# Windowed attention block on one core: q copied ahead of the turned probabilities, v and the second linear map swapped, v spread in half steps, the variance in three parts

## What was changed

On ScalarE, q is copied ahead of the odd quarters' turned probabilities, and v ahead of the exponential of its half; on TensorE q is projected ahead of turning the odd quarter, and the projection of v and the second linear map change places. VectorE spreads v of two quarters with each instruction (512 elements where there were 256, four instructions where there were eight) into a tile twice as wide; the residual additions go behind the normalisation (and, in the second half, behind the scaling of the hidden layer). The layer norm's variance is laid out as 108 x 12 where it was 81 x 16. SyncE's queue loads the residual ahead of the canvas and puts v of the first half ahead of both; GpSimd's addition of b2 waits for the second half's scores where it waited for their maximum.

```diff
--- before.py
+++ after.py
@@ -28,6 +28,7 @@
     ECOLS = PAIRS * 2 * HEADS * 2 * NT
     TCOLS = 288
     HCOLS = 4 * PX
+    PARTS, PART = 3, 108
     NWIN = 128
     FEAT = NT * NWIN
     HALF = NT * C * NWIN
@@ -66,7 +67,7 @@
         kmask = [sb(f"kmask{j}", HEADS * QCOLS) for j in range(2)]
         vnat = [sb(f"vnat{j}", 8 * C) for j in range(2)]
         vc = [sb(f"vc{q}", 4 * IMGS * HD) for q in range(2)]
-        vd = [sb(f"vd{n}", 16 * C) for n in range(2)]
+        vd = [sb(f"vd{n}", 32 * C) for n in range(2)]
         prob = [sb(f"prob{j}", ECOLS) for j in range(2)]
         top = [sb(f"top{j}", ECOLS // NT) for j in range(2)]
         total = [sb(f"total{j}", ECOLS // NT) for j in range(2)]
@@ -78,9 +79,9 @@
         hid_sq = sb("hid_sq", HCOLS)
         hid_sc = sb("hid_sc", HCOLS)
         act_hid = sb("act_hid", HCOLS)
-        ln_var = sb("ln_var", IMGS)
-        ln_rstd = sb("ln_rstd", IMGS)
-        ln_wide = sb("ln_wide", IMGS * HID)
+        ln_var = sb("ln_var", PARTS * 4)
+        ln_rstd = sb("ln_rstd", PARTS * 4)
+        ln_wide = sb("ln_wide", PARTS * P)
 
         ident = sb("ident", P)
         minus_half = sb("minus_half", IMGS)
@@ -126,7 +127,7 @@
         k_in = [[sem(f"k_in{j}{q}") for q in range(2)] for j in range(2)]
         v_put = [[sem(f"v_put{j}{q}") for q in range(2)] for j in range(2)]
         v_in = [[sem(f"v_in{g}{q}") for q in range(2)] for g in range(2)]
-        v_wide = [sem(f"v_wide{r}") for r in range(4)]
+        v_wide = [sem(f"v_wide{j}") for j in range(2)]
         o_put = [[sem(f"o_put{h}{q}") for q in range(2)] for h in range(2)]
         o_in = sem("o_in")
         x_turned = [sem(f"x_turned{j}") for j in range(2)]
@@ -266,7 +267,7 @@
             def get_v(i, par):
                 q = (par - LAG_SCORE) % 2
                 put = landed(i, par, LAG_SCORE) if isinstance(i, int) else landed(i + 1024, par, LAG_SCORE) - 8192
-                after(sp, v_wide[3], steps(i, par, LAG_SCORE, 2))
+                after(sp, v_wide[1], steps(i, par, LAG_SCORE, 2))
                 for j in range(2):
                     sp.wait_ge(v_put[j][q], put)
                 for g in range(2):
@@ -287,16 +288,16 @@
             def iteration(i, par):
                 if runs(i, par, LAG_SCORE):
                     get_v(i, par)
+                if runs(i, par, -1):
+                    load_x(i, par, -1)
+                if runs(i, par, LAG_PROJ):
+                    put_v(i, par, 0)
+                if runs(i, par, LAG_HID):
+                    load_res(i, par, LAG_HID)
                 if runs(i, par, LAG_AV + 1):
                     get_o(i, par, LAG_AV + 1)
-                if runs(i, par, -1):
-                    load_x(i, par, -1)
-                if runs(i, par, LAG_HID):
-                    load_res(i, par, LAG_HID)
                 if runs(i, par, LAG_PROJ):
-                    put_v(i, par, 0)
                     mask_k(i, par, 0)
-                if runs(i, par, LAG_PROJ):
                     put_v(i, par, 1)
                     mask_k(i, par, 1)
                 if runs(i, par, LAG_OUT):
@@ -343,14 +344,14 @@
 
             def pixel_rstd(i, par):
                 pool.wait_ge(ln_var_ready, steps(i, par, LAG_HID))
-                nc.gpsimd.tensor_tensor(ln_rstd[0:PX, :], ln_var[0:PX, :], minus_half[0:PX, :],
+                nc.gpsimd.tensor_tensor(ln_rstd[0:PART, :], ln_var[0:PART, :], minus_half[0:PART, 0:PARTS * 4],
                                         ALU.pow).then_inc(ln_rstd_ready, 1)
 
             def add_b2(i, par):
                 q = (par - LAG_HID) % 2
 
                 if runs(i, par, LAG_SCORE):
-                    pool.wait_ge(maxed[1], steps(i, par, LAG_SCORE))
+                    pool.wait_ge(scored[1], steps(i, par, LAG_SCORE))
                 pool.wait_ge(xres_in[q], landed(i, par, LAG_HID, 2))
                 xr = view(xres[q], 0, PX, 0, (C, IMGS), (1, C))
                 nc.gpsimd.tensor_tensor(xr, xr, view(b2_row, 0, PX, 0, (0, IMGS), (1, C)), ALU.add).then_inc(biased, 1)
@@ -436,8 +437,8 @@
             def widen_rstd(i, par):
                 act.wait_ge(ln_rstd_ready, steps(i, par, LAG_HID))
                 after(act, ln_spread, steps(i, par, LAG_HID, 1))
-                nc.scalar.activation(view(ln_wide, 0, PX, 0, (HID, IMGS), (1, HID)),
-                                     view(ln_rstd, 0, PX, 0, (1, IMGS), (0, HID)), ACT.Copy).then_inc(ln_wide_ready, 1)
+                nc.scalar.activation(view(ln_wide, 0, PART, 0, (HID, PARTS * 4), (1, HID)),
+                                     view(ln_rstd, 0, PART, 0, (1, PARTS * 4), (0, HID)), ACT.Copy).then_inc(ln_wide_ready, 1)
 
             def gelu(i, par):
                 act.wait_ge(ln_scaled, steps(i, par, LAG_OUT))
@@ -456,29 +457,35 @@
                     gelu(i, par)
                 if runs(i, par, LAG_HID):
                     copy_hid(i, par)
+                if runs(i, par, LAG_PROJ):
+                    copy_v(i, par, 0)
                 if runs(i, par, LAG_SCORE):
                     exponential(i, par, 0)
                 if runs(i, par, LAG_AV):
                     copy_av(i, par, LAG_AV, 0)
+                if runs(i, par, LAG_PROJ):
+                    copy_q(i, par, 0)
+                if runs(i, par, LAG_AV):
                     copy_w(i, par, 1)
                 if runs(i, par, LAG_PROJ):
-                    copy_q(i, par, 0)
-                    copy_v(i, par, 0)
                     copy_k(i, par, 0)
                 if runs(i, par, LAG_AV):
                     copy_av(i, par, LAG_AV, 1)
                     copy_w(i, par, 2)
                     put_o(i, par, LAG_AV, 0)
+                if runs(i, par, LAG_PROJ):
+                    copy_v(i, par, 1)
                 if runs(i, par, LAG_SCORE):
                     exponential(i, par, 1)
                 if runs(i, par, LAG_HID):
                     widen_rstd(i, par)
                 if runs(i, par, LAG_AV):
                     copy_av(i, par, LAG_AV, 2)
+                if runs(i, par, LAG_PROJ):
+                    copy_q(i, par, 1)
+                if runs(i, par, LAG_AV):
                     copy_w(i, par, 3)
                 if runs(i, par, LAG_PROJ):
-                    copy_q(i, par, 1)
-                    copy_v(i, par, 1)
                     copy_k(i, par, 1)
 
             whole(act, iteration)
@@ -573,20 +580,20 @@
 
             def pixel_var(i, par):
                 dve.wait_ge(var_done, steps(i, par, LAG_HID))
-                nc.vector.tensor_scalar(ln_var[0:PX, :], ps[0:PX, VAR_AT:VAR_AT + IMGS], 1e-5, None,
+                nc.vector.tensor_scalar(ln_var[0:PART, :], ps[0:PART, VAR_AT:VAR_AT + PARTS * 4], 1e-5, None,
                                         ALU.add).then_inc(ln_var_ready, 1)
 
-            def widen_v(i, par, lag, r):
+            def widen_v(i, par, lag, j):
                 q = (par - lag) % 2
-                if r == 0:
+                if j == 0:
                     for g in range(2):
                         dve.wait_ge(v_in[g][q], landed(i, par, lag, HEADS))
-                after(dve, av_done[(r + 2) % 4], steps(i, par, lag, 1 if r < 2 else 0))
+                after(dve, av_done[2 * j + 1], steps(i, par, lag, 1))
                 for h in range(HEADS):
-                    ins = nc.vector.tensor_scalar(view(vd[r % 2], 0, P, h * HD, (4 * C, 4), (C, 4), (1, HD)),
-                                                  view(vc[q], 0, P, r * 4 * HD, (IMGS * HD, 4), (HD, 4), (1, HD)),
+                    ins = nc.vector.tensor_scalar(view(vd[j], 0, P, h * HD, (8 * C, 4), (C, 8), (1, HD)),
+                                                  view(vc[q], 0, P, j * 8 * HD, (IMGS * HD, 4), (HD, 8), (1, HD)),
                                                   head_mask[:, h:h + 1], None, ALU.mult)
-                ins.then_inc(v_wide[r], 1)
+                ins.then_inc(v_wide[j], 1)
 
             def scale_hid(i, par):
                 dve.wait_ge(ln_spread, steps(i, par, LAG_HID))
@@ -608,26 +615,19 @@
                     shift(i, par, 0)
                 if runs(i, par, 0):
                     group_stats(i, par, 0)
-                if runs(i, par, LAG_OUT):
-                    add_y(i, par, 0)
-                if runs(i, par, LAG_AV):
-                    widen_v(i, par, LAG_AV, 2)
-                if runs(i, par, 0):
                     group_var(i, par, 0)
                 if runs(i, par, LAG_SCORE):
                     invert(i, par, 0)
                 if runs(i, par, 0):
                     normalise(i, par, 0)
+                if runs(i, par, LAG_OUT):
+                    add_y(i, par, 0)
                 if runs(i, par, LAG_HID):
                     pixel_var(i, par)
-                if runs(i, par, LAG_AV):
-                    widen_v(i, par, LAG_AV, 3)
                 if runs(i, par, LAG_SCORE):
                     shift(i, par, 1)
                 if runs(i, par, 0):
                     group_stats(i, par, 1)
```

(43 more changed lines are left out.)

## What the kernel has to compute

```python
def block(x):                                  # x: 8192 images, 9 x 9 pixels, 64 channels, fp32
    xn = group_norm(x, groups=32)              # groups of two channels, over all pixels of an image
    qkv = xn @ w_qkv.T                         # 192 outputs
    win = qkv[:, 3x3 windows, stride 2, 4x4 grid]          # 16 windows of 9 pixels
    q, k, v = heads(win)                       # 4 heads of 16
    attn = softmax(q @ k.T * 16 ** -0.5 + bias)            # 9 x 9 per window and head
    out = attn @ v
    canvas = overlapping windows added back onto the 9 x 9 pixels
    h = layer_norm(canvas @ w1.T + b1, 32 channels) * ln_g + ln_b
    return x + gelu(h) @ w2.T + b2             # exact gelu
```

## Baseline

| what | value |
|---|---|
| time, median of 3 | 10611.32 us (10609.73 to 10613.62) |
| profiled execution, its own time | 10615.5 us |
| profiled execution, span | 10613.7 us |
| TensorE matmul busy | 9851.4 us, 93% |
| TensorE weight load busy | 7766.3 us, 73% |
| VectorE busy | 9393.3 us, 89% |
| ScalarE busy | 7707.5 us, 73% |
| GpSimd busy | 5163.2 us, 49% |
| granted TensorE clock | 0.998 of full |
| DMA | 1744.99 MB, mean 164 GB/s |
| chain that ended last | ACT 28%, PE 23%, DVE 22%, issue 18%, SPq 4%, DMA 3% |

### Its profile

The page is one execution under the profiler, slowest core; times in us unless marked ns, Lnnn a source line. Parts: engine busy times, 40 slices in busy tenths (PEclk is TensorE's granted clock), DMA queues, the critical chain, the costliest instruction groups (busy, mean ns, idle before and its releaser), DMA issues.

```text
span 10613.7 us, 484141 instructions
## 1 busy us (share of the span) xinstructions
PE 9851.4 (93%) x187904; PEld 7766.3 (73%) x187904; DVE 9393.3 (89%) x32801; ACT 7707.5 (73%) x14330; POOL 5163.2 (49%) x4115
## 2 busy tenths in 40 slices
PE   8999999999999999999999999999999999999998
PEld 6777777777777777777777777777777777777776
DVE  7988888888899888889888888898989888898887
ACT  5777777777777777777777777777777777777776
POOL 4444444444444444444444444444444444444444
PEclk9999999999999999999999999999999999999999
DMA  5777777777777777777777777777777777777776
GB/s 138 166 165 165 166 167 166 164 165 165 166 165 166 165 167 166 165 165 164 166 166 165 166 166 167 165 165 165 165 166 166 165 166 166 167 165 164 165 165 150
DMA packets 4215499, 1744.99 MB, mean 164 GB/s; under 512 B 3403680, under 2 KB 4149792, under 8 KB 4215456
## 3 DMA queue, kind: packets, MB, share of 16 engines
q1 hardware_dynamic: 3003040, 1442.28, 58.6%
q10 hardware_dynamic: 1212416, 302.12, 13.8%
HBM read 894.12 MB, written 660.60 MB: 146 GB/s over the span
## 4 chain that ended last, share of the span: by engine, by line
ACT 28%; PE 23%; DVE 22%; issue 18%; SPq 4%; DMA 3%; ACTq 1%; POOL 1%; DVEq 0%; POOLq 0%
ACT qbd L383 8%; PE ps L723 7%; ACT turned L409 6%; PE ps L674 6%; ACT L403 6%; DVE vd L586 5%; PE ps L698 5%; PE ps L711 4%; DVE prob L562 4%; DVE top L557 3%; DMA xres<-in_x 3%; DVE xn L549 2%; ACT hid L431 2%; ACT act_hid L445 2%; SPq L276 2%
## 5 line engine op out<-in xcount | busy, mean ns | idle before, releaser
L586 DVE TENSOR_SCALAR vd<-vc,cst 128x256 f32<-128x256 f32 x8192 | 3066.1, 437 | 424.8 <-PE ps L723 394.1
L330 POOL TENSOR_TENSOR gn_rstd<-gn_var,minus_half 128x4 f32<-128x4 f32 x1024 | 1034.4, 1010 | 3657.6 <-DVE gn_var L541 3657.6
L723 PEld LDWEIGHTS ps<-turned,vd 128*64 128x64 f32 x65536 | 2078.3, 138 | 897.4 <-issue 893.7
L723 PE MATMUL ps<-turned,vd 128*64 128x36 f32 x65536 | 2313.3, 227 | 2.6 <-ACT turned L409 2.1
L356 POOL TENSOR_TENSOR xres<-xres,b_row 81x1024 f32<-81x1024 f32 x512 | 1236.3, 2415 | 1485.9 <-DMA xres<-in_x 1485.8
L409 ACT ACTIVATE turned<-ps 64x288 f32<-64x288 f32 x4096 | 1728.9, 422 | 181.2 <-PE ps L711 134.1
L338 POOL TENSOR_TENSOR wgt<-prob,total 128x288 f32<-128x288 f32 x2048 | 1426.0, 718 | 278.6 <-DVE total L572 278.6
L346 POOL TENSOR_TENSOR ln_rstd<-ln_var,minus_half 81x16 f32<-81x16 f32 x512 | 1483.8, 2898 | 17.5 <-DVE ln_var L576 17.5
L403 ACT ACTIVATE prob<-prob 128x576 f32<-128x576 f32 x1024 | 700.3, 684 | 1078.1 <-DVE prob L562 1072.4
L711 PE MATMUL ps<-cst,wgt 128*128 128x128 f32 x8192 | 1355.3, 287 | 0.0
L549 DVE TENSOR_SCALAR xn<-ps,gn_mean,gn_rstd 128x90 f32<-128x90 f32 x4096 | 1201.2, 356 | 128.4 <-POOL gn_rstd L330 128.4
(11 more groups left out here) (68 smaller groups left out, 14519.2 us busy)
## 6 DMA issues: line engine op xcount, KB each, us to landing
o_scr<-att ACTq DMA_DIRECT2D x2048, 144.0 KB, 3.6
canvas<-o_scr SPq DMA_DIRECT2D x512, 576.0 KB
vc<-v_scr SPq DMA_DIRECT2D x4096, 60.0 KB, 2.2
v_scr<-vnat SPq DMA_DIRECT2D x1024, 180.0 KB, 4.2
kmask<-knat SPq DMA_DIRECT2D x4096, 45.0 KB, 2.4
xin<-in_x SPq DMA_DIRECT2D x512, 320.0 KB, 5.1
xres<-in_x SPq DMA_DIRECT2D x512, 320.0 KB, 5.3
out_y<-xres SPq DMA_DIRECT2D x512, 320.0 KB, 3.5
```

The lines of the kernel that those rows point to most:

```text
L586: ins = nc.vector.tensor_scalar(view(vd[r % 2], 0, P, h * HD, (4 * C, 4), (C, 4), (1, HD)), view(vc[q], 0, P, r * 4 * HD, (IMGS * HD, 4), ...
L723: ins = nc.tensor.matmul(ps[64 * e:64 * e + 64, to:to + 36], vd[r % 2][:, at:at + C], view(turned[r], 0, P, ((k * 4 + a) * 2 + e) * 18, (N ...
```

## Forecast, written ahead of the run

No engine full; two nearly equal chains bound a step: ScalarE with TensorE (net about -1.1 us) and VectorE (-0.1 to -1.0 us). The longer counts: -0.8 us times 512, -410 us, giving 10200 us, 8 in 10 between 9960 and 10500.

## Measured

New time over old: 0.9843, so faster.

| | before | after |
|---|---|---|
| time, median | 10610.52 us (10609.68 to 10613.62, 4 runs) | 10444.46 us (10441.11 to 10447.49, 4 runs) |
| a step (time over 512) | 20.72 us | 20.40 us |
| span of the profiled execution | 10613.7 us | 10445.6 us |
| TensorE busy | 9851.4 us, 93% | 9791.1 us, 94% |
| VectorE busy | 9393.3 us, 89% | 8919.2 us, 85% |

The ratio is 0.9843, 95% interval 0.9826 to 0.986. The change makes the kernel faster, by 166 us where 410 us was forecast: 0.32 us a step where it was 0.8 us.

The account below looks back on a forecast made before the run.

Parts of the forecast that it names:

- chains of nearly equal length: Whole step, about 20.7 us: one chain over ScalarE and TensorE, one on VectorE up to the scaled hidden layer, set it.
- much of that goes: GpSimd's addition of b2 falls under the scores' maximum and the statistics, recovering much of gn_dev's 0.6 us a step.
- The sum on VectorE's chain: Second half's scores to scaled hidden layer: +0.5 us from spreading and residual addition, against gn_dev's 0.6 us; net -0.1 to -1.0 us.
- the wider spreading: VectorE's spreading of v grows from 1.1 to about 2.1 us; with the residual addition leaving (about 0.6 us), +0.5 us.
- The hold before: VectorE's gn_dev lost 2.0 us during GpSimd's addition of b2; mean 467 ns against some 160 ns, 0.6 us a step.
- The strongest way to slower: VectorE's wider spreading of v is held for the addition of b2's whole 2.4 us: about +0.6 us a step, 10920 us.
- TensorE as the floor: Experiments' rival: TensorE, 94% busy, has nothing left; time stays above 10,340 us with the hold gone; no chance given.

## Looking back

### Why the prediction had the right sign and two and a half times the gain

The forecast was 10200 us (9960 to 10500): two chains of nearly equal length, one over ScalarE and TensorE made 1.1 us a step shorter by copying q ahead of the turned probabilities, the other on VectorE made 0.1 to 1.0 us shorter, and the longer counts: -0.8 us. Measured were 10444.46 us, -0.32 us a step.

- **Main cause of the outcome.** While GpSimd adds b2, VectorE's spreading of v is held 1.98 us a step on the chain that ends last, and that costs 0.93 us a step. With the addition cut to one of sixteen images, the kernel after took 9969.84 us instead of 10444.46 us, 0.93 us a step less; the same cut in the kernel before gave only 0.15 us (10536.47 us instead of 10613.37 us). Without the hold the whole change is thus worth 566.6 us, 1.11 us a step; the hold takes 0.78 us of that back, as it costs 0.93 us after and 0.15 us before, and some 0.33 us are left (0.32 us in the first measurement). That the cut also spared GpSimd's own time isn't the reason: with the full addition kept, and only VectorE's spreading moved out of its way, the kernel after took 9979.05 us.
- **The step that failed: "much of that goes".** The forecast said that of the 0.6 us a step that the addition of b2 cost in gn_dev, much would go, as an earlier load of the residual and a looser wait would let the addition fall under the scores' maximum and the statistics. gn_dev did get its time back, but the same hold fell on the spreading ahead of it. For the addition's start is set by the landing of the residual, before and after: GpSimd waited 1156.5 us in all for it after the change. In the step read, the residual landed 2.8 us behind the second half's scores where it had been 4.1 us, and the spreading began 2.6 us behind the scores, 0.21 us ahead of the addition. It was held and took 3.74 us instead of 1.66 us. Over the run the hold came to 1.98 us a step after and 1.72 us before (busy time against the runs with the cut addition): it didn't shrink. From the scores to the scaled hidden layer VectorE's chain took 9.46 us in a step before and 9.52 us after, and not 0.1 to 1.0 us less. The idea itself was sound: with q copied late again, in steps 2.64 us longer, GpSimd waited mostly for the scores (1221.6 us) and less for the residual, and the hold fell to 0.30 us a step.
- **The sum on VectorE's chain.** The forecast's own terms, +0.5 us for the wider spreading and -0.6 us for gn_dev, give -0.1 us at best; it doesn't say where the other end, -1.0 us, comes from. By its rule that the longer chain counts, -0.1 us would have been about 10560 us. So the 0.8 us rested on a part of the range that was not worked out.
- **The hold before was mis-sized.** The forecast counted gn_dev alone, 0.6 us a step from a stretch of ten steps. Over the whole run gn_dev lost 0.33 us, and the spreading of v lost 1.40 us that the forecast didn't see: its mean of 437 ns, against 350 ns undisturbed, stood in the costliest of VectorE's groups in the profile before. So most of the hold was in the spreading before, too.
- **The strongest way to slower was nearly the right mechanism.** The forecast named it, the wider spreading held for the whole addition, and priced it at 10920 us. It happened, 1.98 us on average of an addition of 2.45 us, and the kernel was still faster. The forecast doesn't show how its 0.6 us is added up; what it didn't weigh is that most of this hold, 1.72 us, was there before, and that the rest of the change was worth 1.11 us a step.
- **Right in the main: chains of nearly equal length before.** Taking the hold away from the kernel before gave only 0.15 us a step, though VectorE got 1.72 us of it back. Moving q alone gave 0.41 us (10403.13 us), though it takes two overlaps of 0.84 us from ScalarE's chain. Other waits cover the rest, and they are not two chains only: with q moved alone, the chain that ended last ran 17% over SyncE's queue and 8% over the residual's landing. The whole change with the addition cut is 1.26 us a step below the kernel before. Moving q alone also beats the whole change, by 41 us: with the hold in place, the other parts together cost more than they gave.
- **Partly wrong: the wider spreading.** It was priced at 2.1 us in the second half, twice a quarter step. Undisturbed it takes 1.66 us, as each instruction has a fixed cost (0.156 us, worked out below). The residual addition that left took 0.57 us on the chain before, so the two cancel and there was no +0.5 us. Cut into instructions of 256 elements, with everything else kept, the kernel after took 10737.45 us, 0.57 us a step more and 1.1% above the kernel before: the gain hangs on the wide instructions.
- **The place of the hold decides.** With the second half's spreading moved ahead of the scores' maximum, into idle time of VectorE, the kernel after took 9979.05 us with the full addition of b2, nearly as good as the 9969.84 us with it cut. VectorE still loses 0.90 us a step to the addition, now in gn_dev.
- **TensorE as the floor** was the rival. It falls for the kernel after, where 0.93 us a step could still be had. In both kernels near 9970 us TensorE is 97% busy and has 56% of the chain that ended last, so there it is the likely limit; whether less work on TensorE would make them faster was not tried.

The Trainium skill, in "SBUF — State Buffer", section "Who interferes with whom", says that VectorE and GpSimd share one pair of SBUF ports as an exclusive lock, that tensor_scalar can take it in a two-port mode and a VectorE operation with two SBUF inputs meets GpSimd's reads, and that the later one blocks fully. The traces agree for the addition of b2: the tensor_scalar of the spreading took 3.74 us instead of 1.66 us, gn_dev (both inputs in SBUF) 2.13 us instead of 0.16 us, while the subtraction just ahead of gn_dev, with one input in PSUM, took 0.15 us during the same addition.

### What to carry to other kernels

When one engine can be held by another's long operation, sum the hold over every line that it can hit (busy time against undisturbed busy time), in the whole run and not in one stretch. When the line that it hit in one stretch moves away, it falls on whatever stands there. Ask what starts the long operation: a looser wait doesn't help while another wait, here the residual's landing, ends later. Then ask whether the held place is on the chain that ends last: much the same hold cost 0.15 or 0.93 us a step, and moving one operation into idle time was worth 465 us. Where several chains are nearly equal, a repair alone looks weak (0.15 us for the hold, 0.41 us for q), while the whole change without the hold gave 1.26 us; the two repairs without the other parts were not run together.

### What the runs showed of the hardware

- A wait of TensorE can cost more than its length, though not each one does. With q copied late again in the kernel after, TensorE stood idle 1.44 us, and the next 7 us were granted at 0.52 of the clock; a wait of 1.35 us one step earlier was followed by 6.82 us at 1.00. The mean over the run was 0.892 and the time rose by 1352 us, though a step at full clock was only 0.40 us longer. In the kernel before, with shorter idle times in the same place (431 us in all against 916 us), the clock stayed at 0.998. The Trainium skill, in "TensorE: Matmul & The Clock Gate", section "What's actually happening", says that a monitor grants 1.2 or 2.4 GHz by how busy the array has been recently; the trace agrees with the two levels.
- The spreading costs 0.418 us for each instruction of 512 elements and 0.287 us for each of 256 (busy time over count, undisturbed): 0.51 ns for each further element and some 0.156 us fixed. The Trainium skill, in "VectorE: DVE Perf Modes", section "Mode 2×_2P — use both read ports for one tensor", says that a tensor_scalar between SBUF tensors can give two results a cycle; the slope agrees with that at the 0.96 GHz that the page gives, 0.52 ns by its figures (an estimate).
- Not every GpSimd operation holds VectorE. During the power of the pixel variances, 2.27 us on GpSimd by the profile, whose spans are rough on that engine, the spreading started 0.23 us behind it and took 1.68 us, as if alone. So the full block told above for the later one did not show here. Why the addition of 1024 elements holds and the power of 12 doesn't was not tried.
